# Causal zeros in the exponentials by a GpSimd select in place of a mask matmul

**Profile.** One profiled execution on the slowest core, in us unless ns is written; L12 is line 12 of the kernel. 1 busy time (PEld: TensorE's weight loads), 2 busy tenths in 40 slices (PEclk: granted clock), 3 DMA queues, 4 the chain that ended last, 5 costly groups with the idle time before them and its releaser, 6 DMA issues. The chain is left out here.

```text
span 873.9 us, 15115 instructions
## 1 busy us (share of the span) xinstructions
PE 755.2 (86%) x5208; PEld 483.5 (55%) x5209; DVE 521.8 (60%) x1174; ACT 419.7 (48%) x776; POOL 253.8 (29%) x344
## 2 busy tenths in 40 slices
PE   1487989999999999989999999985269999999993
PEld 0212333434434434655655565554269999999992
DVE  3375787788889788678776776623723333333330
ACT  1214767566656666546555455440044444444430
POOL 3423334102222212213110100201235555555542
PEclk9999999999999999999999999876579999999997
DMA  8897517314612511615645503511013333333331
GB/s 145 266 331 173 184 53 230 110 49 106 180 49 61 146 50 37 170 50 164 187 147 164 167 31 121 170 50 48 1 32 50 49 49 49 49 49 48 45 42 18
DMA packets 48434, 89.98 MB, mean 103 GB/s; under 512 B 9351, under 2 KB 33931, under 8 KB 47215
## 3 DMA queue, kind: packets, MB, share of 16 engines
q1 hardware_dynamic: 34346, 63.66, 25.4%
q0 software_dynamic: 10944, 22.97, 12.3%
q10 hardware_dynamic: 3092, 2.67, 1.1%
HBM read 54.87 MB, written 34.15 MB: 102 GB/s over the span
## 5 line engine op out<-in xcount | busy, mean ns | idle before, releaser
L761 ACT ACTIVATE probs<-score_k 128x512 f32<-128x512 f32 (+3 forms) x512 | 249.1, 515 | 223.3 <-PE score_k L1260 113.2
L1042 DVE TENSOR_REDUCE neg_max<-score_q 128x1 f32<-128x512 f32 (+3 forms) x512 | 284.2, 580 | 106.2 <-PE score_q L1244 61.5
L1256 PE MATMUL score_k<-w 99*128 99x512 bf16 (+3 forms) x384 | 138.5, 361 | 12.8 <-DMA w<-max_rows 7.7
L1240 PE MATMUL score_q<-w 97*128 97x512 bf16 (+3 forms) x384 | 143.3, 375 | 5.5 <-DVE neg_max L1042 5.4
L1487 PE MATMUL up<-h_t,up_weights 128*128 128x128 f32 x1248 | 147.8, 277 | 0.0
L1487 PEld LDWEIGHTS up<-h_t,up_weights 128*128 128x128 f32 x1248 | 144.7, 194 | 0.1
L1240 PEld LDWEIGHTS score_q<-w 97*128 97x128 bf16 x384 | 40.4, 105 | 93.6 <-DVE neg_max L1042 56.9
L1606 DVE TENSOR_TENSOR g_t<-up,silu 128x512 f32<-128x512 f32 x39 | 27.0, 692 | 102.5 <-ACT silu L1524 102.5
L1518 ACT ACTIVATE up_weights<-w 128x2048 f32 x39 | 74.4, 1911 | 14.8 <-issue 10.2
L1431 POOL DMA_INDIRECT out<-y,rows_o x39 | 62.6, 1604 | 50.7 <-DVE y L1612 49.8
L1524 ACT ACTIVATE silu<-up 128x512 f32<-128x512 f32 x39 | 23.3, 597 | 112.2 <-PE up L1487 112.2
(11 more groups left out here) (195 smaller groups left out, 977.0 us busy)
## 6 DMA issues: line engine op xcount, KB each, us to landing
w<-in_w POOLq DMA_DIRECT2D x24, 512.0 KB, 5.6
w<-ka_d SPq DMA_DIRECT2D x3, 1536.0 KB, 11.5
w<-qa_d SPq DMA_DIRECT2D x3, 1536.0 KB, 10.9
x<-in_x SPq DMA_DIRECT2D x8, 512.0 KB, 6.9
ka_d<-w SPq DMA_DIRECT2D x4, 768.0 KB, 4.2
qa_d<-w SPq DMA_DIRECT2D x8, 384.0 KB, 4.5
qb_d<-w SPq DMA_DIRECT2D x8, 384.0 KB, 3.5
w<-qb_d SPq DMA_DIRECT2D x2, 1536.0 KB
```

What stands on the lines that cost most here:

```text
L761: nc.scalar.activation(probs[:, e % PT_QUADS, i, q0:S], score_k[n % SK_BUFS][:, q0:S], ACT.Exp, scale=SCALE[is_b(cc)]).then_inc(exp_done, 1)
L1042: nc.vector.tensor_reduce(neg_max[:, g, h * NT + i:h * NT + i + 1], score_q[n % SQ_BUFS][:, 0:width], AX.X, ALU.max, negate=True).then_inc ...
L1240: ins = nc.tensor.matmul(score_q[n % SQ_BUFS][:, 0:width], stacks(c)[0][0:ROWS_MAX, j, i * P:(i + 1) * P], stacks(c)[1][0:ROWS_MAX, kv(c, ...
L1256: ins = nc.tensor.matmul(score_k[n % SK_BUFS][:, q0:S], stacks(cc)[1][0:ROWS_EXP, kv(cc, h), kt * P:(kt + 1) * P], stacks(cc)[0][0:ROWS_EX ...
```

**Old kernel.**

| | before |
|---|---|
| median of 3 runs | 871.22 us |
| profiled execution, its own time | 875.66 us |
| span of the profiled execution | 873.9 us |
| PE / DVE / ACT / POOL busy, whole span | 755.2 / 521.8 / 419.7 / 253.8 us |
| granted TensorE clock, mean | 0.953 |
| PE busy at 430 to 505 us (causal units), of 75 us | 70.09 us |
| DVE / ACT / POOL busy in the same 75 us | 53.61 / 38.76 / 9.29 us |
| mask matmul of score_k (L1260) | x256, 57.3 us busy, 224 ns each |

**Reference program.**

```python
scores = jnp.einsum('bqhd,bkhd->bhqk', q, k) * scale
causal = jnp.tril(jnp.ones((S, S), dtype=bool))
scores = jnp.where(causal[None, None], scores, jnp.finfo(scores.dtype).min)
probs = jax.nn.softmax(scores, axis=-1)
attn = jnp.einsum('bhqk,bkhd->bqhd', probs, v).reshape(B, S, NH * HD)
```

**Modification.** The second matmul into score_k goes, with its mask constant. In causal units GpSimd waits for the four exponentials of a quad and writes zeros into the diagonal block of each of the four heads (128 x 4 x 128 elements) where the key is later than the query. The matmuls of the quad wait for that select in place of the exponentials, and are issued behind tile i = 2 in place of i = 1. The mask matmul of score_q, for the maxima, stays. The GpSimd chains of end_a and end_b stand two steps later in GpSimd's order.

```diff
@@ -48,7 +48,7 @@
 MAX_ROWS = (97, 98)
 ROWS_MAX, ROWS_EXP = 97, 99
 LEAD = 6
-PV_AT = 1
+PV_AT = (1, 2)
 SQ_BUFS, SK_BUFS, PT_QUADS, VB_BUFS = 3, 2, 2, 3
 QUADS = NG * NT
 TOKENS = B * S
@@ -257,6 +256,7 @@
         max_t_ps, max_hi_done, max_lo_done = sem("max_t_ps"), sem("max_hi_done"), sem("max_lo_done")
         max_row_in = [sem(f"max_row_in{g}") for g in range(NG)]
         exp_ready, exp_done, pv_quads = sem("exp_ready"), sem("exp_done"), sem("pv_quads")
+        later_zeroed = sem("later_zeroed")
         o_copied, sum_ready, rec_done = sem("o_copied"), sem("sum_ready"), sem("rec_done")
         rec_spread, share_ready, o_done, o_paired = sem("rec_spread"), sem("share_ready"), sem("o_done"), sem("o_paired")
 
@@ -649,16 +649,24 @@
 
             def run(c, beside):
                 for j in steps(c, beside):
+                    if (found := behind(j, LEAD + 1, c)) and is_b(found[0]):
+
+                        cc, e = found
+                        wait(pool, exp_done, cc * TILES + GH * (e + 1))
+                        at = P * (e % NT)
+                        diagonal = probs[:, e % PT_QUADS, :, at:at + P]
+                        nc.gpsimd.affine_select(diagonal, diagonal, [[0, GH], [1, P]], ALU.is_ge, 0.0, base=0,
+                                                channel_multiplier=-1).then_inc(later_zeroed, 1)
                     for f, piece in beside.get(j, ()):
                         f(piece)
 
             schedule(run, {
                 "gates": {0: gates}, "prep_a": {0: prep_a, 7: prep_a_thirds},
                 "spread_va": {0: spread_va(0), 1: spread_va(1), 3: spread_va(2), 7: spread_va(3)},
-                "end_a": {-2: end_a_bias, 0: end_a},
+                "end_a": {-2: end_a_bias, 2: end_a},
                 "prep_b": {1: rope_sum(0), 3: rope_sum(1), 5: b_thirds(0), 6: rope_sum(2), 7: b_thirds(1),
                            9: b_thirds(2)},
-                "end_b": {0: end_b}, "weights": {0: expert_weights}, "weights_2": {0: expert_weights_2}})
+                "end_b": {2: end_b}, "weights": {0: expert_weights}, "weights_2": {0: expert_weights_2}})
 
         @block.scalar
         def _(act):
@@ -806,7 +814,7 @@
 
                 dve.wait_ge(first_in, 16 * len(first_consts))
                 dve.wait_ge(fold_in, 16 * len(fold_consts))
-                for dst, src in ((ident_bf[:], ident[:]), (mask_qk[:], masks[:, 0, :]), (mask_kq[:], masks[:, 1, :])):
+                for dst, src in ((ident_bf[:], ident[:]), (mask_qk[:], mask_qk_raw)):
                     nc.vector.tensor_copy(dst, src).then_inc(fold_copied, 1)
                 dve.wait_ge(folded, 2)
                 nc.vector.tensor_copy(wo_a[:], score_q[0][:].rearrange("p (g n) -> p g n", g=2)).then_inc(fold_copied, 1)
@@ -1098,7 +1106,7 @@
                     ins = nc.tensor.matmul(score_q[0][:, g // 2 * D:(g // 2 + 1) * D], bd_v[:, g % 2, :], wo_a_raw[:, g, :],
                                            start=g % 2 == 0, stop=g % 2 == 1)
                 ins.then_inc(folded, 1)
-                pe.wait_ge(fold_copied, 5)
+                pe.wait_ge(fold_copied, 4)
 
             reader = [None]
 
@@ -1255,12 +1263,9 @@
                             wait(pe, exp_done, cc * TILES + bank_read(n, SK_BUFS))
                             ins = nc.tensor.matmul(score_k[n % SK_BUFS][:, q0:S],
                                                    stacks(cc)[1][0:ROWS_EXP, kv(cc, h), kt * P:(kt + 1) * P],
-                                                   stacks(cc)[0][0:ROWS_EXP, h, q0:S], start=True, stop=not is_b(cc))
-                            if is_b(cc):
-                                ins = nc.tensor.matmul(score_k[n % SK_BUFS][:, q0:q0 + P], ident_bf[:], mask_kq[:],
-                                                       start=False, stop=True)
+                                                   stacks(cc)[0][0:ROWS_EXP, h, q0:S], start=True, stop=True)
                             ins.then_inc(exp_ready, 1)
-                        if i == PV_AT and (found := behind(j, LEAD + 1, c)):
+                        if (found := behind(j, LEAD + 1, c)) and i == PV_AT[is_b(found[0])]:
 
                             cc, f = found
                             g, kt = f // NT, f % NT
@@ -1271,7 +1276,10 @@
                                 else:
                                     wait(pe, va_done, cc * NG + g + 1)
                                 wait(pe, o_copied, cc * NG + g)
-                            wait(pe, exp_done, cc * TILES + GH * (f + 1))
+                            if is_b(cc):
+                                wait(pe, later_zeroed, (cc - B) * QUADS + f + 1)
+                            else:
+                                wait(pe, exp_done, cc * TILES + GH * (f + 1))
                             for h in range(GH):
                                 ins = nc.tensor.matmul(pv[STRIP * h:STRIP * (h + 1), q0:S],
                                                        (vb[(cc - B) % VB_BUFS] if is_b(cc) else va)[:, kt, kv(cc, g * GH + h), :],
...
```

More of the change, by code:

```diff
@@ L122, in attention_phase @@
         mask_qk = sb("mask_qk", [P, P], BF16)
-        mask_kq = sb("mask_kq", [P, P], BF16)
         cos_q = sb("cos_q", [P, S])
@@ L195, in attention_phase @@
         bd_v = probs[0:GH * HD, 0, 0, 2 * P:4 * P].rearrange("p (i m) -> p i m", i=2)
-        masks = probs[:, 0, 1, 0:2 * P].rearrange("p (i k) -> p i k", i=2)
+        mask_qk_raw = probs[:, 0, 1, 0:P]
         wo_a_raw = probs[0:GH * HD, 1, 0:2, :].rearrange("p a (g n) -> p (a g) n", n=D)
@@ L207, in attention_phase @@
         first_consts = [(ident[:], "ident"), (bd_q, "bd_q"), (bd_k, "bd_k")]
-        fold_consts = [(masks[:, 0, :], "mask_qk"), (masks[:, 1, :], "mask_kq"), (bd_v, "bd_v"), (wo_a_raw, "wo_a"),
+        fold_consts = [(mask_qk_raw, "mask_qk"), (bd_v, "bd_v"), (wo_a_raw, "wo_a"),
                        (pick_sum[:], "pick_sum")]
@@ L1644, in constants @@
     return {
-        "ident": np.eye(P, dtype=np.float32), "pick_sum": pick, "mask_qk": later, "mask_kq": later.T,
+        "ident": np.eye(P, dtype=np.float32), "pick_sum": pick, "mask_qk": later,
         "cos_q": cos.repeat(P // HD, axis=0), "sin_q": sin.repeat(P // HD, axis=0),
```

**Estimate beforehand.** TensorE was taken to set the pace in the causal units, ScalarE's exponentials close behind. 871 us - 15 (mask) + 10 (select stalls) + 13 (weight loads), about 879, plus 1 for DVE/POOL disturbance: 880 us, 859 to 898 in 8 of 10 cases.

**After the run.** The kernel now needs 5.5% more time.

| | before | after |
|---|---|---|
| median, side by side | 875.31 us (4 runs) | 925.4 us (4 runs) |
| ratio | | 1.0548, 95% interval 1.0446 to 1.0651 |
| profiled execution, its own time | 875.66 us | 926.43 us |
| its span, mean granted clock | 873.9 us, 0.953 | 924.7 us, 0.899 |
| first exponential of causal unit 4 to the last one of unit 7 | 345.7 to 588.2 | 348.6 to 637.0 |

The forecast was 880 us in a range of 859 to 898; the kernel became slower by 5.5%. Of the 50.8 us between the two spans, 45.9 lie in the causal units (288.4 against 242.5 us).

A forecast was written before the change was run, and what follows sets the result against it.

The forecast's parts named there:

- The sign: Whole kernel: slower, 880 us from 871; chance of slower by over 1% 0.48, within 1% 0.27, faster by over 1% 0.25.
- The mechanism that was forecast: Causal quads: PV waits for the new POOL select, 10 us, and weight loads hold selects back, 13 us.
- costs that had been set to nothing: Causal units: moving the small POOL chains costs nothing; PV's later place and the clock get no term.
- The removed mask matmul: Causal score tiles: each mask holds PE 0.06 us, so 256 tiles free 15 us at most.
- part was expected to come back as waits: Causal score tiles: PE stands before the next score matmul until an exponential frees a bank; no size given.
- a small stall in most quads: Before PV: 0.77 us of room for 1.1 us, a 0.3 us stall; up to 19 us over 64 quads, 10 taken.
- That the matmuls by the values come one tile later: Causal quads: PV would start about 0.45 us later, counted within the select's 0.77 us of room.
- Sixteen weight loads: POOL's order, causal units: loads awaiting a step's last row maximum delay the next quad's select, 0.8 us each, 13 us.
- Moving the small POOL chains two steps later: POOL's order in the causal units: this move costs nothing.
- The clock: TensorE in the causal units: the prediction's sum has no term for a change of clock.
- DVE and POOL were to disturb each other: Causal units: the two engines disturbing each other adds 1 us.

**Why the prediction was wrong.**

The sign was right and the size was not: 9 us more were forecast and 50 came (925.4 against 875.3 us, forecast range 859 to 898). The mechanism that was forecast, a select that comes late to TensorE, is about half of the loss, and it acted through a few long stalls and not through a small one in most quads. The rest is in costs that had been set to nothing.

The main cause has two parts. TensorE, which sets the pace, waits for selects that are held up behind other work of POOL (26.5 us by the medians), and the matmuls by the values (PV), issued one tile later, no longer fill time in which TensorE has to wait (17.6 us). A chain of kernels shows it (medians; the kernel before took about 872 us beside all of them but the last, 875 us beside that one):

- the mask matmul left out and nothing added: 870.7 us;
- then PV one tile later: 888.4;
- then 64 selects on a scratch tile that nobody waits for, with the norm chains of POOL (the short sequences of end_a and end_b) two steps later: 898.9;
- then the selects waited for, but with the weight loads issued by SyncE and the norm chains cut short: 902.2;
- the whole chains back: 914.5;
- the loads back on POOL, which is the changed kernel: 925.4.

How large each part is depends on what is counted, as some of the differences are no larger than the spread of four runs:

| part | medians | ratios to the kernel before | causal units of the profiled runs |
|---|---|---|---|
| PV one tile later | 17.6 us | 2.2% | 13.2 us |
| the selects and later chains, not waited for | 10.6 us | 1.3% | 4.2 us |
| waiting for the selects | 26.5 us | 2.1% | 34.9 us |

By all three, waiting for the select and the later place of PV are the two main parts. Both are clear of the noise: 1.0548 (1.0446 to 1.0651) against 1.0337 (1.029 to 1.0385) for the wait, 1.0207 (1.0156 to 1.0258) against 0.9985 (0.9949 to 1.002) for the place. Within the wait, 12.3 us went with the norm chains, which is clear of the noise as well (1.0509 against 1.0344), and 10.9 with the loads, which by the times alone is not (1.0548 against 1.0509). What the loads and the chains would save where no select stands behind them was not tried.

Step by step:

- The removed mask matmul was to free 0.06 us each, 15 us at most. As a bound it stands, but it was entered whole into the sum, though part was expected to come back as waits. Leaving out the matmul alone took the kernel to 870.7 us beside 872.1, a ratio of 0.9985 (0.9949 to 1.002). In the profile single steps became 0.12 to 0.23 us shorter and the causal units 6.4 us; over whole runs nothing measurable was left.
- A full quad was to have 0.77 us of room for 1.1 us of select and hand-overs, so a small stall in most quads, 10 us in all: this step failed. The select took 0.635 us at the median, not 0.9, and the two hand-overs some 0.07 and 0.05 us, not 0.2. The 42 of 64 selects that were not held back started within 0.08 us of the last exponential, and ahead of PV in those quads TensorE was idle 1.7 us in all. With the loads moved to SyncE and the chains cut short, waiting for the selects cost 3.3 us by the medians (902.2 against 898.9), which four runs each cannot tell from nothing. The Trainium skill, GPSIMD Engine Reference, section Engine selection, has two-input elementwise work of GpSimd at about half VectorE's rate and one-input work at "roughly line-rate"; the trace agrees in that the select over 128x512 took half of the 1.27 us of the two-input addition.
- That the matmuls by the values come one tile later was counted as room for the select and not as a cost: this step failed. It alone took the kernel from 870.7 to 888.4 us. Behind tile 1 the four matmuls had filled time in which TensorE otherwise waits for a reciprocal and for exponentials. In the step of unit 5 that was compared, TensorE stood idle 0.21 us for the reciprocal and ScalarE waited 0.59 us in place of 0.42 for a score tile.
- Sixteen weight loads were to hold the next select back for 13 us. The mechanism was right and the size near. The count was short: 24 are issued in the causal units, sixteen by one line of the program and eight by another. Behind 17 of them a select was late, and from the score matmul ahead to PV 16.6 us passed there, where about 5 are normal (0.3 each).
- Moving the small POOL chains two steps later was to cost nothing. What failed is that these chains were looked at for their own deadline and not for who stands behind them in POOL's order: with selects there, each of the four stands directly ahead of a select that is due. One select was 4.93 us late, two 1.95 us, and one behind a chain and a load 2.59. Cutting the chains to one and two short operations took 12.3 us off. Whether the move itself cost anything was not tried. By the program the old place would have been worse, with three selects behind each chain in place of one, as a chain cannot start before VectorE's statistics, which came about when the exponentials of quad 6 were done.
- The clock was left out of the sum. At the lower level, 1.2 GHz, TensorE ran for some 75 us of the causal units, where before it was 19. During a stall of 1.89 us the clock fell, and it stayed at 0.50 for 6.8 us, in which eight matmuls took 2.08 us in place of 1.11. With the selects not waited for, these units were 34.9 us shorter; 25.0 of that were stalls, so some 10 us are left for the clock, an estimate by difference. But the stalls behind late selects are not all of it: 36 of the 75 us are one stretch at the end of the last unit, and with the loads on SyncE and the chains cut short the causal units still ran at 0.87. What else lowers the clock there stays open. The Trainium skill, TensorE: Matmul & The Clock Gate, section What's actually happening, says that the gate follows how busy the array has recently been; the trace agrees in that the 0.50 began inside the stall.
- DVE and POOL were to disturb each other for 1 us: too little, but no more than a small part. With all 64 selects running and nobody waiting for them, DVE's 423 operations of the causal units took 3.6 us longer in sum (167.0 against 163.4). The selects alone do not explain even that: with all of them running and waited for, and the weight loads issued by SyncE, it was 163.7 us. Whatever else makes up the 11.7 us between the kernel without selects (870.7) and the one with unwaited selects and PV in the old place (882.4) stays open.

**What to carry to other kernels.**

Before work moves to an idle engine, and another engine will wait for its result, list everything that stands ahead of each such operation in that engine's program order, waits included; a low busy share (POOL had 9 us in 75 here) says nothing about it. A wait on the engine that sets the pace costs its own length and can cost a spell at the lower clock besides, as the 6.8 us behind the 1.89 us stall here. And an instruction that is moved to give a new dependency room leaves a hole at its old place: look at what it had covered there, and try the move alone.

**What the runs showed of the hardware.**

- The affine select over 128x512 float32 in SBUF, written in place, took 624 to 1,117 ns, 635 at the median. It began 0.07 to 0.08 us behind the last exponential where nothing held it back, and TensorE's matmul began 0.05 us behind its end where it was waited for.
- An elementwise power on 128x4 tiles on GpSimd took 1.04 us; the sums and products of the same size around it took 0.20 to 0.23.
- DVE's addition of two SBUF tiles (128x512) took 681 ns at the median without selects and 767, up to 1,299, in the kernel whose unwaited selects ran on GpSimd: the four of eight that ran beside a select took 799 to 1,299. The product of a PSUM tile and an SBUF tile of the same size stayed at 680 and 681 ns at the median. The Trainium skill, GPSIMD Engine Reference, section Specifications, names VectorE instructions with two SBUF inputs among those that contend with GpSimd; the trace agrees.
